# Iterated 3x3 factorisation block on 8 cores: a new order of the head, paired channel sums, an earlier copy, and strips of 7 and 7 slots

### What does this kernel compute?

```python
x_norm = layernorm_cf(x, ln1_w, ln1_b)              # over the 96 channels
x = x + nnmf_conv2d(relu(x_norm), w_nnmf)
xl = transpose(x, (0, 2, 3, 1))
h = layernorm_last(xl, ln2_w, ln2_b)
h = gelu(h @ w1 + b1, approximate=False) @ w2 + b2  # 96 -> 384 -> 96
return transpose(xl + h, (0, 3, 1, 2))

def nnmf_conv2d(x, weight):                         # 3x3, padding 1, 4 groups of 24 channels
    w = abs(weight); w = w / (w.sum(axis=(1, 2, 3)) + EPS)
    x = x / (x.sum(axis=1) + EPS)
    h = full(1 / 96)
    for i in range(25):
        recon = conv_transpose2d(h, w)
        h = h * conv2d(x / (recon + EPS), w)
        h = h / (h.sum(axis=1) + EPS)
    return h
```

### What was edited?

- Head: 14 constant matmuls run ahead of the mean of x. The high parts of the weights are made in two portions between ScalarE's squares, and TensorE and VectorE wait on them block by block. The sums of x are taken before the first transposed products, which run in the order A0, B0, A1, B1, A2, A3, B2, B3. x is scaled plane by plane, planes 2 and 3 inside the first iteration. The halo is cleared before the scaling. The copies into the convolution weights move into the first iteration.
- Every sum over channels with the matrix of -1 becomes two matmuls of 64 output columns in place of one of 128.
- In each iteration the two copies of plane 2 of strip A stand on either side of B's channel inverse, no longer behind it and behind two normalisations.
- The strips are cut 7 and 7 (7 and 8 with the halo).

```diff
--- before.py
+++ after.py
...
-CUT = 8
+CUT = 7
 H_CUT = (0, CUT, SLOTS)
...
+        WARM_UP = 14
         TAP_BLOCKS = [(q, row) for q in range(4) for row in range(2) if 0 <= row + 2 - q < 3]
...
             def xseed_step(it, s, g):
+                if it == 0:
+                    pool.wait_ge(x_ready[s], g + 1)
                 pool.wait_ge(seed_ready[s], nth(it, g))
...
             for it in range(N_ITER):
+                xseed_step(it, A, 0)
+                xseed_step(it, B, 0)
+                xseed_step(it, A, 1)
                 if it == 0:
-                    pool.wait_ge(x_ready, A + 1)
-                xseed_step(it, A, 0)
-                if it == 0:
-                    xseed_step(it, A, 1)
-                    pool.wait_ge(x_ready, B + 1)
-                xseed_step(it, B, 0)
-                if it > 0:
-                    xseed_step(it, A, 1)
-                xseed_step(it, A, 2)
-                xseed_step(it, B, 1)
+                    xseed_step(it, B, 1)
+                    xseed_step(it, A, 2)
+                else:
+                    xseed_step(it, A, 2)
+                    xseed_step(it, B, 1)
                 xseed_step(it, A, 3)
...
                         before_each(n)
-                    last = pe.matmul(dst, negones[:, :], src, start=n == 0, stop=n == len(srcs) - 1)
+                    for tile in (0, 64):
+                        last = pe.matmul(dst[tile:tile + 64], negones[:, tile:tile + 64], src,
+                                         start=n == 0, stop=n == len(srcs) - 1, skip_group_check=True)
                     if after_each:
...
                 pe.wait_ge(part_done[s], (it + 1) * 2)
-                pe.matmul(channel_bank(s), negones[:, :], usum[:, h_slots(s), :], start=True, stop=False)
+                for tile in (0, 64):
+                    pe.matmul(channel_bank(s)[tile:tile + 64], negones[:, tile:tile + 64], usum[:, h_slots(s), :],
+                              start=True, stop=False, skip_group_check=True)
                 pe.wait_ge(u_ready[s], nth(it, GROUPS - 1))
-                pe.matmul(channel_bank(s), negones[:, :], h_plane(s, GROUPS - 1), start=False, stop=True)\
-                    .then_inc(chan_done[s], 1)
+                for tile in (0, 64):
+                    last = pe.matmul(channel_bank(s)[tile:tile + 64], negones[:, tile:tile + 64],
+                                     h_plane(s, GROUPS - 1), start=False, stop=True, skip_group_check=True)
+                last.then_inc(chan_done[s], 1)
...
+            for _ in range(WARM_UP):
+                pe.matmul(ps[:, 0:128], negones[:, :], negones[:, :], start=True, stop=True)
             x_mean(A)
...
             variance(LN_X, B, r_size(B))
-            pe.wait_ge(wt_high_set, 1)
-            pe.wait_ge(wt_low_set, 1)
+            x_sum(A)
+            pe.wait_ge(wt_high_set, len(TAP_BLOCKS))
+            pe.wait_ge(wt_low_set, len(TAP_BLOCKS))
             pe.wait_ge(h_filled, 1)
...
             transposed_first(A, 0)
+            x_sum(B)
+            transposed_first(B, 0)
             transposed_first(A, 1)
-            x_sum(A)
-
-            pe.wait_ge(x_scaled, 1)
+            transposed_first(B, 1)
             transposed_first(A, 2)
+            pe.wait_ge(x_inverted, A + 1)
             transposed_first(A, 3)
-            transposed_first(B, 0)
-            transposed_first(B, 1)
-            x_sum(B)
-            pe.wait_ge(x_scaled, GROUPS + 1)
+            pe.wait_ge(x_inverted, B + 1)
             transposed_first(B, 2)
...
-            act.wait_ge(wt_cleared, 1)
-            act.wait_ge(w_normalised, 1)
-            for q, row in TAP_BLOCKS:
-                first = 3 * (row + 2 - q)
-                last = act.activation(wt_t[Q * q:Q * (q + 1), 0, :, :, row, :],
-                                      w_nrm[Q * q:Q * (q + 1)].rearrange("p (g t i) -> p g t i", g=GROUPS, i=Q)
-                                      [:, :, first:first + 3, :], ACT.Copy, scale=-W_SCALE)
-            last.then_inc(wt_high_set, 1)
+            def high_weights(blocks):
+                act.wait_ge(wt_cleared, 1)
+                act.wait_ge(w_normalised, 1)
+                for q, row in blocks:
+                    first = 3 * (row + 2 - q)
+                    act.activation(wt_t[Q * q:Q * (q + 1), 0, :, :, row, :],
+                                   w_nrm[Q * q:Q * (q + 1)].rearrange("p (g t i) -> p g t i", g=GROUPS, i=Q)
+                                   [:, :, first:first + 3, :], ACT.Copy, scale=-W_SCALE).then_inc(wt_high_set, 1)
             act.wait_ge(guard_set, 1)
+            act.wait_ge(ln_par_in, 16)
             squares(LN_X, A, r_size(A), xn_plane)
-            act.wait_ge(ln_par_in, 16)
+            high_weights(TAP_BLOCKS[:2])
             deviation_seed(LN_X, A, r_size(A), G_LN1)
             squares(LN_X, B, r_size(B), xn_plane)
+            high_weights(TAP_BLOCKS[2:])
             deviation_seed(LN_X, B, r_size(B), G_LN1)
             affine(LN_X, A, xn_plane, ACT.Relu, 0)
+            affine(LN_X, B, xn_plane, ACT.Relu, 0)
+            x_sum_seed(A)
+            x_sum_seed(B)
...
                     recon_seed(it, A, 0)
+                    recon_seed(it, B, 0)
                     recon_seed(it, A, 1)
-                    x_sum_seed(A)
-                    affine(LN_X, B, xn_plane, ACT.Relu, 0)
                     recon_seed(it, A, 2)
-                    recon_seed(it, B, 0)
-                    x_sum_seed(B)
                 recon_seed(it, B, 1)
...
-            def low_weights():
-                dve.wait_ge(wt_high_set, 1)
-                for q, row in TAP_BLOCKS:
+            def low_weights(first_block, blocks):
+                for n, (q, row) in enumerate(blocks):
+                    dve.wait_ge(wt_high_set, first_block + n + 1)
                     first = 3 * (row + 2 - q)
-                    last = dve.scalar_tensor_tensor(
+                    dve.scalar_tensor_tensor(
                         wt_t[Q * q:Q * (q + 1), 1, :, :, row, :],
...
                         [:, :, first:first + 3, :], -W_SCALE, wt_t[Q * q:Q * (q + 1), 0, :, :, row, :],
-                        ALU.mult, ALU.subtract)
-                last.then_inc(wt_low_set, 1)
+                        ALU.mult, ALU.subtract).then_inc(wt_low_set, 1)
             def conv_weights():
-                dve.transpose(w_tr, w_nrm).then_inc(weight_step, 1)
                 dve.wait_ge(weight_step, 6)
...
-            def inverse(seeds, s, slots, guard_value):
-
-                total, inv = sum_bank(s, slots), norm_strip(norm, s, slots)
-                dve.wait_ge(norm_seed_ready, seeds + 1)
-                step(dve.scalar_tensor_tensor(total, total, -guard_value, inv, ALU.add, ALU.mult))
-                step(dve.scalar_tensor_tensor(inv, total, 2.0, inv, ALU.add, ALU.mult))
-
             def centre(ln, s, slots, signal, src, dst):
...
-            def normalise_x(s):
-                for g in range(GROUPS):
-                    dve.scalar_tensor_tensor(xn_plane(s, g), xn_plane(s, g), R_SCALE, norm_strip(norm, s, r_size(s)),
-                                             ALU.mult, ALU.mult).then_inc(x_scaled, 1)
-
-                dve.wait_ge(x_scaled, (s + 1) * GROUPS)
+            def clear_halo(s):
+
+                dve.wait_ge(affine_done, (s + 1) * GROUPS)
+                dve.wait_ge(x_sum_done, s + 1)
                 if s == A:
-                    dve.memset(xn[0:Q, :, 0:1, :], 0.0).then_inc(x_ready, 1)
+                    dve.memset(xn[0:Q, :, 0:1, :], 0.0).then_inc(halo_cleared[s], 1)
                 else:
-                    dve.memset(xn[Q:2 * Q, :, SLOTS:R_SLOTS, :], 0.0)
-                    dve.memset(xn[2 * Q:4 * Q, :, SLOTS:R_SLOTS, :], 0.0).then_inc(x_ready, 1)
+                    dve.memset(xn[Q:2 * Q, :, SLOTS:R_SLOTS, :], 0.0).then_inc(halo_cleared[s], 1)
+                    dve.memset(xn[2 * Q:4 * Q, :, SLOTS:R_SLOTS, :], 0.0).then_inc(halo_cleared[s], 1)
+                dve.wait_ge(halo_cleared[s], s + 1)
+
+            def x_inverse(s):
+                total, inv = sum_bank(s, r_size(s)), norm_strip(norm, s, r_size(s))
+                dve.wait_ge(norm_seed_ready, STRIPS + s + 1)
+                step(dve.scalar_tensor_tensor(total, total, -EPS, inv, ALU.add, ALU.mult))
+                dve.scalar_tensor_tensor(inv, total, 2.0, inv, ALU.add, ALU.mult).then_inc(x_inverted, 1)
+                dve.wait_ge(x_inverted, s + 1)
+
+            def normalise_x(s, g):
+                dve.scalar_tensor_tensor(xn_plane(s, g), xn_plane(s, g), R_SCALE, norm_strip(norm, s, r_size(s)),
+                                         ALU.mult, ALU.mult).then_inc(x_ready[s], 1)
...
             centre(LN_X, B, r_size(B), x_mean_done, xn_plane, xn_plane)
-            low_weights()
+            low_weights(0, TAP_BLOCKS[:2])
             scale_to_unit(0, A, r_size(A), LN1_EPS, xn_plane)
-            conv_weights()
+            low_weights(2, TAP_BLOCKS[2:4])
```

(42 more changed lines are left out.)

### What does the profiler show before the change?

One profiled execution on the slowest core, in us unless ns is written; L12 is line 12 of the kernel. 1 busy time (PEld: TensorE's weight loads), 2 busy tenths in 40 slices (PEclk: granted clock), 3 DMA queues, 4 the chain that ended last, 5 costly groups with the idle time before them and its releaser, 6 DMA issues.

```text
span 947.9 us, 16680 instructions; the slowest of 8 cores (943.3 to 947.9 us)
## 1 busy us (share of the span) xinstructions
PE 885.6 (93%) x6328; PEld 426.7 (45%) x6328; DVE 646.4 (68%) x1303; ACT 560.3 (59%) x1064; POOL 487.2 (51%) x512
## 2 busy tenths in 40 slices
PE   5699999999999999999999999999999999999587
PEld 2344444434544444454454444445444444444234
DVE  6668767766876866776687676677768667766721
ACT  3537557656755755675575575567557556655252
POOL 1037556555654655565475565556556556555000
PEclk9879999999999999999999999999999999999898
DMA  4033113212212311221231131122123113212242
GB/s 110 11 97 74 37 40 75 47 44 59 62 42 48 76 43 42 67 56 41 54 71 38 42 76 47 38 67 56 44 52 75 34 44 73 47 45 60 77 138 73
DMA packets 58625, 55.07 MB, mean 58 GB/s; under 512 B 16208, under 2 KB 58288, under 8 KB 58416
## 3 DMA queue, kind: packets, MB, share of 16 engines
q1 hardware_dynamic: 52320, 51.40, 22.1%
q10 hardware_dynamic: 6224, 2.60, 1.1%
HBM read 6.63 MB, written 4.42 MB: 12 GB/s over the span
## 4 chain that ended last, share of the span: by engine, by line
PE 79%; DVE 11%; ACT 4%; DMA 3%; POOL 1%; issue 1%; SPq 0%; DVEq 0%
PE ps L454 40%; PE ps L415 25%; PE ps L461 4%; PE ps L463 4%; DVE h L890 3%; PE ps L402 3%; ACT norm L580 2%; ACT norm L583 1%; DVE ps L887 1%; DVE ps L884 1%; POOL xseed L351 1%; DVE h_odd L896 1%; DMA r_odd<-r_even 1%; PE ps L563 1%; DMA n_scratch<-xn 1%
## 5 line engine op out<-in xcount | busy, mean ns | idle before, releaser
L454 PE MATMUL ps<-r_even,wt_c 128*64 128x448 f32 (+1 forms) x1200 | 407.6, 495 | 2.0 <-DMA r_odd<-r_even 1.0
L454 PE MATMUL ps<-r_odd,wt_c 128*64 128x448 f32 (+1 forms) x1200 | 407.6, 495 | 0.0
L415 PE MATMUL ps<-h_odd,wt_t 128*64 128x448 f16 (+1 forms) x1728 | 323.7, 345 | 23.7 <-DVE h_odd L900 22.5
L415 PE MATMUL ps<-h_even,wt_t 128*64 128x448 f16 (+1 forms) x1728 | 323.7, 345 | 0.0
L351 POOL TENSOR_TENSOR xseed<-xn,seed 128x448 f32<-128x448 f32 (+1 forms) x200 | 211.6, 1086 | 128.4 <-ACT seed L636 85.4
L454 PEld LDWEIGHTS ps<-r_even,wt_c 128*64 128x64 f32 x1200 | 161.2, 136 | 218.2 <-issue 135.0
L415 PEld LDWEIGHTS ps<-h_odd,wt_t 128*64 128x64 f16 x1728 | 184.6, 109 | 160.6 <-DVE h_odd L900 32.9
L367 POOL TENSOR_TENSOR h_even<-h,h_even 128x448 f16<-128x448 f32 (+1 forms) x192 | 171.3, 902 | 50.6 <-ACT h_even L656 42.5
L415 PEld LDWEIGHTS ps<-h_even,wt_t 128*64 128x64 f16 x1728 | 184.6, 109 | 0.0
L454 PEld LDWEIGHTS ps<-r_odd,wt_c 128*64 128x64 f32 x1200 | 161.4, 137 | 12.7 <-issue 12.7
L877 DVE TENSOR_TENSOR h<-h,ps 128x336 f32<-128x336 f32 (+1 forms) x192 | 105.0, 558 | 83.3 <-PE ps L454 79.6
(11 more groups left out here) (75 smaller groups left out, 637.7 us busy)
## 6 DMA issues: line engine op xcount, KB each, us to landing
r_odd<-r_even SPq DMA_DIRECT2D x100, 116.0 KB, 2.2
h_odd<-h_even SPq DMA_DIRECT2D x192, 60.0 KB, 2.0
r_odd<-r_even SPq DMA_DIRECT2D x100, 101.5 KB, 2.2
h_odd<-h_even SPq DMA_DIRECT2D x192, 45.0 KB, 2.0
x_res<-in_x_phases_dram SPq DMA_DIRECT2D x1, 1568.0 KB, 8.4
xn<-in_x_shifted_dram SPq DMA_DIRECT2D x4, 224.0 KB, 8.9
y_scratch<-h SPq DMA_DIRECT2D x1, 896.0 KB, 4.2
n_scratch<-xn SPq DMA_DIRECT2D x1, 896.0 KB, 4.1
```

The lines of the kernel that those rows point to most:

```text
L415: last = pe.matmul(dst[tile:tile + 64], wt_t[:, w_part, g, kx, :, :] .rearrange("p a b -> p (a b)"), src[:, g, h_part, a:e, col:col + W], ...
L454: last = pe.matmul(dst[tile:tile + 64], wt_c[:, g, kx, :, :].rearrange("p a b -> p (a b)"), src[:, g, a:e, kx:kx + W], start=kx == 0, stop ...
```

### How long did it take before?

| what | us |
|---|---|
| median of 3 runs | 947.76 |
| profiled execution | 949.66, span of its slowest core 947.9 |
| busy TensorE (PE) | 885.6, 93% of the span |
| busy VectorE (DVE) | 646.4, 68% |
| busy ScalarE (ACT) | 560.3, 59% |
| busy GpSimd (POOL) | 487.2, 51% |
| first f32 convolution (L454) on the chain | from 53.34 |
| idle PE before the transposed products (L415) | 23.7 in all, 22.5 of it until DVE h_odd L900 |

### What did the forecast say?

TensorE was taken to set the pace from first to last convolution, after a head chained through all engines. Sum: 947.8 - 10 (head) - 20 (copy) - 7 (sums) + 1 (tail) = 912 us, range 898 to 930 us.

### Did it help?

The kernel now needs 2.9% less time.

The changed kernel takes 920.15 us (median of 4 runs, 918.56 to 922.25), 0.9707 of the kernel before (95% interval 0.968 to 0.9734): 27.8 us less, where the forecast was 36 less (912 us, 898 to 930). In a few runs of most kernels the cores of one die were granted a lower clock and took longer; these runs are in no ratio and no time given here.

The account below looks back on a forecast made before the run.

Parts of the forecast that it names:

- The copy and the strips: Iterations: earlier upward copy of plane 2, 0.85 us 24 times, 20 us; strips hold as many columns, products cost the same.
- the prediction's risk: 7-slot strips bring TensorE to low parts and ratios before their DMAs land: over 1.6 us waiting an iteration, about 952 us.
- The paired sums: Channel sums in each iteration: paired half-width matmuls take 2.63 us, not 3.20; half of 0.57 us counted 25 times, 7 us.
- The head: Before the first convolution: sums first and constant matmuls during x's load take one block off the chain, about 10 us.
- The tail: After the iterations: the tail waits for a longer strip B, 1 us more.

### Why was the prediction right and wrong?

The time fell by 27.8 us (0.9707 of 948, 95% interval 0.968 to 0.9734) where 36 were forecast. The main cause is that TensorE, which sets the pace, no longer stands still once an iteration for the upward copy of plane 2 of strip A (VectorE's copy of its high part into h_odd, shifted up). Before, 22.5 us of idle TensorE ended with that copy; in the changed kernel all idle time before the transposed products is 6.0 us. With the two copies alone put back in their old place the changed kernel took 0.9983 of the kernel before, 26.2 us more (differences here are those of the ratios to the kernel before, times 949 us), and 31.9 us of that wait were back. By the chain of waits an iteration takes 32.41 us; of the kernel before, most took 33.55. On core 0 the way from the second iteration's first transposed product to the last convolution's last step fell from 810.7 to 784.7 us, 26.0 us. The prediction had counted 20 for the copy and 7 for the sums over channels; that the sum fits so well is partly luck, as the first was too high and the second too low.

**The copy and the strips (20 us and 0).** That TensorE waits for this copy, and that it lands in time behind the channel inverse, was right. Of its way forward the prediction counted the two normalisations, 0.92 us, and left out the downward copy that also went ahead of the inverse (0.51 us on the chain of the kernel before). That strips of 7 and 7 cost the same as 8 and 6 because they hold as many columns was wrong, as a step. They decide where the wait goes:

- Strips of 7 and 7 alone made the kernel before 8.2 us slower. 33.3 us of waiting for the copy stand there, 22.5 before. The two normalisations of a longer strip B ahead of it take 1.03 us together, 0.92 before; that TensorE also comes to plane 2 of a shorter strip A sooner is argued, not shown.
- The earlier copy alone made it only 9.1 us faster. Of the wait for the copy at most 0.3 us were left, but 9.4 us of waiting before convolutions then ended with ScalarE's copy of the ratio (0.9 before). VectorE, whose ratio that copy waits for, was itself slower: the same 288 shifted copies cost it 154.6 us, 106.1 before, 2 us more an iteration.
- Both together, with the new head and the paired sums of head and tail, gave 18.7 us, and the head alone 3.9: 14.8 us for the pair, against 0.9 for the sum of the two alone. The traces say the same: the way from the second iteration's first transposed product to the last convolution (median of the 8 cores) is 810.4 us with the head alone and 796.1 with the pair too, 14.3 less.

With strips of 8 and 6 in the changed kernel (0.9852 of the kernel before, 13.8 us more) the chain runs for 20.66 us from strip A's channel sum to the next convolution without TensorE, and VectorE is busy for 18.34 us of it. A strip A of 7 slots makes its normalisations shorter (0.56 us, not 0.62; those of strip B get longer by as much) and lengthens the convolutions of strip B that cover them (5.93 us, not 5.24). The shifted copies also weigh less on VectorE with 7 and 7: 130.8 us in all, not 157.1, about 1.1 us an iteration. Which of these takes VectorE out of the way is argued from the rows; the run shows only that the cut does it.

Part of the gain came back as the prediction's risk had it, as waits for the low copies, the shifted copies of h's low part that go by DMA. With all of the change but the paired sums of the iterations, TensorE waits 9.2 us before the transposed products, and 7.1 of them end with that DMA, 1.2 in the kernel before. So at most 2.1 of 22.5 us are still for the upward copy, 20.4 are gone as counted, 5.9 came back, and 14.5 stay, close to the 14.8 measured. It was far from the 1.6 us an iteration at which all would be eaten.

**The paired sums (7 us).** Right in sign, but too small, and mostly not by the way that was counted: with the sums of the iterations put back to 128 columns the changed kernel took 0.9803 of the kernel before, 9.1 us more. The prediction had the sums themselves 0.28 us an iteration shorter; they are 0.09 shorter (3.20 us, 3.11 in pairs), and another 0.15 stand in the convolutions behind the sum (6.08 us, 5.93 in pairs). These 0.24 us make some 6 us of TensorE's own, near the 7 by luck. The page "TensorEngine Tiling (Array Packing)" of the Trainium skill says under "Key Properties" that a change of tiling mode drains TensorE. The trace agrees in sign, with those 0.24 us for two sums; no run sets the drain apart from other causes. The other 3 us go with shorter waits for the low copies (3.6 us, not 7.1); why pairs shorten them was not tried.

**The head (10 us).** This step failed by the most: one block of products and sums was taken off the chain as won. The head alone gave 3.9 us. The sums do not all come first, as the prediction had it: strip B's still stands behind one plane's products (2.12 us, where it had stood behind 6.92). The first convolution did start some 7 us earlier (43.5 to 47.6 us, 51.7 to 53.3 before, over the 8 cores). But the work taken out of the head, the convolution weights' copies and the scaling of planes 2 and 3, went to VectorE inside the first iteration. GpSimd waited for a scaled plane (4.41 us on the chain), the ratio came late, and TensorE stood still for 3.73 us at one place of a stretch in which it had been busy for 21.66 of 22 us. Its granted clock, 1.00 in the convolutions before that wait, was at the half level (0.50) in the first 5.4 us behind it, so part of the convolutions ran below the full clock all the same, as in the kernel before (0.84 on average in its first 13.01 us of convolutions). The second iteration's first transposed product then comes only 1.4 to 6.1 us earlier, core by core. I had counted time off the chain up to the first convolution and not followed the moved work to where it landed.

**The tail (1 us more)** is not seen: from the last convolution's last step to the end it takes 59.1 to 63.0 us before, over the 8 cores, and 58.9 to 61.4 after, too wide a spread for a term of 1 us.

In sum 3.9 + 14.8 + 9.1 = 27.8 us; it adds up by construction, as each term is the step from one kernel to the next. The forecast of 36 had 6 too much for the head and 5 for the copy, 2 too little for the sums, and 1 taken off for the tail.

### What carries over to other kernels?

When an engine's largest wait is taken away, ask at once which of the lists behind it ends next, and by how much: here 22.5 us of waiting were worth 9 us alone and 15 with the strips cut anew. A cut that holds the same columns still moves when each engine arrives; try it together with the order, since each alone can look poor (8.2 us slower, 9.1 faster) where both pay. Work moved out of the head is won only if the engine that takes it has a gap there: here a start 7 us earlier was worth 3.9.

### What did the runs show of the hardware?

The same f16 copies on VectorE cost 0.24 us or over 1 us, by where they stand against GpSimd. Rows of VectorE and GpSimd from the timeline of the changed kernel with strips of 8 and 6:

```profile
474.32 1.14 POOL L355 TENSOR_TENSOR xseed<-xn,seed 128x448 f32<-128x448 f32 x1
474.48 1.09 DVE L920 COPY h_odd<-h_even 64x336 f16<-64x336 f16 x1
...
476.80 0.24 DVE L916 COPY h_odd<-h_even 64x336 f16<-64x336 f16 x1
477.01 2.12 POOL L355 TENSOR_TENSOR xseed<-xn,seed 128x392 f32<-128x392 f32 x2 [1.55 <-ACT seed L650]
477.05 1.08 DVE L920 COPY h_odd<-h_even 64x336 f16<-64x336 f16 x1
```

A copy that starts while GpSimd is idle takes 0.24 us. One that starts just behind a GpSimd product, at 474.48, ends at 475.57, 0.11 us after the product's end at 475.46; the one at 477.05 ends at 478.13, just after the first of two products of 1.06 us, begun at 477.01. The page "SBUF — State Buffer" of the Trainium skill says under "SBUF: two separate sides" that VectorE and GpSimd share a port pair under an exclusive lock; between GpSimd and a VectorE operation in a 2-port perf mode or with two SBUF inputs, whichever starts first has the pair for the whole instruction, and the other waits. These rows agree. The order and the strips thus set what the copies cost: 288 of them took 106.1 us in the kernel before, 154.6 with the copies alone moved, 157.1 in the changed kernel with strips of 8 and 6, and 130.8 in the changed kernel. On VectorE's list this is of the size of the waits that came back, 1 to 2 us an iteration; that it brings them is argued, as no run took GpSimd out of their way.
